# A decoder's first stage on eight cores: unread products at its two idle ends, beta products in two places, and weight loads with semaphores of their own

## The chip, the cores and the metric

The kernel runs on the 8 cores of one Trainium2 chip, two dies of four cores. Each core works on its own and no core waits for another. The metric is the device time in microseconds (us) of the slowest core.

## The reference, cut to what matters

The program is a two-layer decoder over x (4 sequences of 1024 rows of 256) with a context of 77 rows per sequence. Each of its six parts ends in a layer norm. The change touches the beginning of the first part, an attention by the delta rule:

```python
q = silu(dw_causal_conv(x @ Wq, conv_q_w))
k = silu(dw_causal_conv(x @ Wk, conv_k_w))
v = silu(dw_causal_conv(x @ Wv, conv_v_w))
beta = sigmoid(x @ Wb)
delta_out, _ = delta_rule_chunkwise(q, k, v, beta)
mid_out = dw_causal_conv(v, mid_w)
...
x = layernorm(x + attention(x))
x = layernorm(x + cross_attention(x, ctx))
...
```

`dw_causal_conv` is a filter along the rows, of 4 taps per column for q, k and v and of 25 taps for `mid_out`. Wq, Wk and Wv are 256 by 256, Wb is 256 by 4.

## The kernel before, in words

Each core takes half of one sequence: 512 rows of its own, and the 512 rows ahead of them (the prefix; zeros for a first half). Everything is float32. The work is written as blocks, one after another, in which each engine has its instructions in a fixed order written out by hand; engines meet by semaphores within a block and at a barrier at its end. A product of the source (`pe.matmul`) in float32 is two matmul instructions in the profile; a transpose on PE ("turn") is one. Lines in the profile are those of the helper that issued the instruction.

The first block, from L370, does this.

- SP issues the loads (L202): the identity, the prefix of x in four pieces (`xb`), Wk and Wv (both counted on `kv_in`), the own rows of x (`xa`), Wq, and then constants and weights for later. GpSimd issues Wb, the three 4-tap filters and mid_w, all five counted on `conv_in`; then it zeroes some buffers and, once `conv_in` is full, builds 25 diagonal tap matrices from mid_w (L397).
- PE turns the prefix (`turns[0]`, eight instructions, L281); ACT (L286) and DVE (L290) copy the two halves out of PSUM. Then come ten projections of 512 columns, `project`, four instructions each (L404), numbered 0 to 9: 0 to 3 are k and v of the prefix, 4 to 7 v and k of the own rows, 8 and 9 q of the own rows. The own rows are turned (`turns[1]`) between projections 1 and 2. Ahead of projection 6 stand the beta products of the prefix and of the own rows, `betas`, 16 instructions of 4 columns each (L410). Ahead of projection 8 stand eight instructions of 3 columns, the tails of q's filter (L438).
- ACT takes each projection out of PSUM twice (`take`: once plain, L459, and once scaled by the filter's last tap, L460), takes the betas through tanh (L448), and applies silu to what DVE has filtered (L454). Its `take(0)` waits for `conv_in`.
- DVE copies its half of each turn and filters the projections in pairs, three further taps each, six instructions per pair (`conv`, L493). A pair waits for both of its takes. Between the third and the fourth pair DVE works out beta and its root, ten short instructions.

At the barrier the next block begins: PE turns k (L668, 16 instructions) and q (L676, 8), makes the first four of 25 tap products (L693, 8 instructions), and turns k back once DVE has normalised it (L702). Much later, in the value bank stage, lines L2181 and L2188 are products of 256 columns, 128 instructions each.

```python
for i in range(n_pre, len(jobs)):
    if i == betas_at:
        pe.wait_ge(conv_in, 16 * len(conv_loads))
        betas(0, xpT)
        betas(1, xT)
    ...
    project(i, xT)
```

Of the kernel before, what the change touches and what calls it, by code (L numbers as in the profile page):

```python
# [23 lines left out]
P = 128  # L24
# [3 lines left out]
D = 256  # L28
ND = D // P
L = 1024  # L30
G = L // HALVES
# [41 lines left out]
BLK = 16  # L73
QD = 32
OWN_TAPS = 16
KEEP_ROUTER = 2
BROW = MEM - 1 + G

# [44 lines left out]
def decoder(nc, A, out):  # L123
    ctx = ExitStack()
    with ctx:
# [3 lines left out]
        def sem(name, sems=None):  # L129
            s = nc.semaphore(name)  # L130
            if sems is None:
                return ctx.enter_context(s)
            sems.append(sems[0].enter_context(s))
            return sems[-1]

        PS = ctx.enter_context(nc.psum_tensor("PS", [P, 8, 512], F32))
# [31 lines left out]
        def chunks(a):  # L168
            return a.rearrange("(c p) n -> p c n", p=P)
# [10 lines left out]
        def db(name, shape, dt=F32):  # L180
            return sb(name, shape, dt, delta_only)
# [3 lines left out]
        wqkv = db("wqkv", [P, ND, 3 * D])  # L185
        wbeta = db("wbeta", [P, ND, H])
        convw = db("convw", [P, 3 * ND, KQ])
        localw = db("localw", [P, ND, KL])
        midw = db("midw", [P, ND, KM])

        pool_step, act_step, dve_step = sem("pool_step"), sem("act_step"), sem("dve_step")

        ident_in, prefix_in, kv_in, x_in, q_in, conv_in, delta_in, rest_in = (sem(n) for n in (
            "ident_in", "prefix_in", "kv_in", "x_in", "q_in", "conv_in", "delta_in", "rest_in"))
        ctx_in, late_in, bank_in, x_out = sem("ctx_in"), sem("late_in"), sem("bank_in"), sem("x_out")
        ywkv_in, tern_in, gram_in = sem("ywkv_in"), sem("ternary_in"), sem("gram_in")

# [3 lines left out]
        def load(eng, dst, src, done):  # L201
            eng.dma_start(dst, src, allow_slow_non_contiguous=True).then_inc(done, 16)  # L202

        def tiles(a):
            return a.rearrange("(b p) d -> p b d", p=P)

        conv_loads = [(wbeta[:, :, :], chunks(A["L0_attn_Wb"]))]
        conv_loads += [(convw[:, 2 * i:2 * i + 2, :], chunks(A[n])) for i, n in
                       enumerate(("L0_attn_conv_q_w", "L0_attn_conv_k_w", "L0_attn_conv_v_w"))]
        conv_loads += [(midw[:, :, :], chunks(A["L0_attn_mid_w"]))]  # L210
        delta_loads = [
            (pairs[:, :, :], A["c_pairs"]), (maskI[:, :], A["c_maskI"]),
            (localw[:, :, :], chunks(A["L0_attn_local_w"])), (halves[:, :], A["c_halves"]),
# [15 lines left out]
        lsem = sem  # L229


        lsem = sem
# [81 lines left out]
        def delta_attention(sems):  # L314
# [3 lines left out]
            with st:  # L318
# [3 lines left out]
                def lsem(n):  # L322
                    return sem(n, sems)
# [27 lines left out]
                with sA:  # L351
                    xpT = sb("xpT", [P, ND, G], F32, sA)
                    accq, accs = sb("accq", [P, ND, G], F32, sA), sb("acckv", [P, 2 * ND, 2 * G], F32, sA)
                    rawq, raws = sb("rawq", [P, ND, KQ - 1 + G], F32, sA), sb("rawkv", [P, 2 * ND, KQ - 1 + 2 * G], F32, sA)
                    proj_b, tanh_b, proj, copied, convd, tails, tails_c = (lsem(n) for n in (
                        "proj_beta", "tanh_beta", "proj", "proj_copied", "conv_done", "q_tails", "q_tails_copied"))
                    turns = Turn("x_prefix", xb, xpT, 6, sems), Turn("x_own", xa, xT, 4, sems)
                    betas_at = 2 * (ND + 1)

                    jobs = [(o, own) for own, os in ((0, range(ND, 3 * ND)), (1, (2, 3, 4, 5, 0, 1))) for o in os]  # L360
                    n_pre = 2 * ND
# [8 lines left out]
                    with nc.Block() as block:  # L370
                        @block.sync
                        def _(sp):
                            load(sp, ident[:, :], A["c_ident"], ident_in)
                            for b in range(NB):
                                load(sp, xb[:, b, :], A["x"][b * P:(b + 1) * P, :], prefix_in)
                            for i, n in ((1, "L0_attn_Wk"), (2, "L0_attn_Wv")):
                                load(sp, wqkv[:, :, i * D:(i + 1) * D], chunks(A[n]), kv_in)
                            load(sp, xa[:, :, :], tiles(A["x"][G:2 * G, :]), x_in)
                            load(sp, wqkv[:, :, 0:D], chunks(A["L0_attn_Wq"]), q_in)
                            for dst, src in delta_loads + router_loads:  # L380
                                load(sp, dst, src, delta_in)
                            for dst, src in ctx_loads:
                                load(sp, dst, src, ctx_in)

                        @block.gpsimd
                        def _(pool):
                            for dst, src in conv_loads:
                                load(pool, dst, src, conv_in)
                            do = Steps(pool, pool_step, counts)
                            do(pool.memset(S[:, :, :, :], 0.0), lag=1)  # L390
                            do(pool.memset(W_pre[:, :, :], 0.0), lag=1)
                            do(pool.memset(O4[:, :, 2, :], 0.0), lag=1)
                            pool.wait_ge(ident_in, 16)
                            do(pool.memset(T_pre[:, :, :], 0.0), lag=1)
                            pool.wait_ge(conv_in, 16 * len(conv_loads))
                            for k in range(KM):
                                do(pool.tensor_scalar(tap_of(k), ident[:, :], midw[:, 0, k:k + 1], None, ALU.mult), lag=1)  # L397

                        @block.tensor
                        def _(pe):  # L400
                            def project(i, src):
                                o = jobs[i][0]
                                for c in range(ND):
                                    m = pe.matmul(PS[:, bank_of[i], :], wqkv[:, c, o * P:(o + 1) * P], src[:, c, :], start=c == 0, stop=c == ND - 1)  # L404
                                m.then_inc(proj, 1)

                            def betas(own, src):
                                for b in range(NB):
                                    for c in range(ND):
                                        m = pe.matmul(PS[:, 6 + own, b * H:(b + 1) * H], src[:, c, b * P:(b + 1) * P], wbeta[:, c, :], start=c == 0, stop=c == ND - 1)  # L410
                                m.then_inc(proj_b, 1)

                            pe.wait_ge(ident_in, 16)
                            pe.wait_ge(prefix_in, 16 * NB)
                            turns[0].pe(pe)
                            turns[0].wait(pe)
                            pe.wait_ge(kv_in, 32)
                            project(0, xpT)
                            project(1, xpT)
                            pe.wait_ge(x_in, 16)  # L420
                            turns[1].pe(pe)
                            project(2, xpT)
                            project(3, xpT)
                            turns[1].wait(pe)
                            for i in range(n_pre, len(jobs)):
                                if i == betas_at:
                                    pe.wait_ge(conv_in, 16 * len(conv_loads))
                                    betas(0, xpT)
                                    betas(1, xT)
                                if bank_of[i] < n_pre:  # L430
                                    pe.wait_ge(copied, 2 * bank_of[i] + 2)
                                if i == n_pre + 4:

                                    pe.wait_ge(q_in, 16)
                                    pe.wait_ge(tanh_b, 2)
                                    for o in range(ND):
                                        for c in range(ND):
                                            m = pe.matmul(PS[:, 6, o * H:o * H + KQ - 1], wqkv[:, c, o * P:(o + 1) * P], xpT[:, c, G - KQ + 1:G], start=c == 0, stop=c == ND - 1)  # L438
                                    m.then_inc(tails, 1)
                                project(i, xT)  # L440

                        @block.scalar
                        def _(act):
                            do = Steps(act, act_step, counts)

                            def take_beta(own):
                                act.wait_ge(proj_b, own + 1)
                                do(act.activation(beta[:, passes(own)[0]:passes(own)[-1] + 1, :].rearrange("p b h -> p (b h)"), PS[:, 6 + own, 0:NB * H], ACT.Tanh, scale=0.5), tanh_b, lag=1)  # L448
# [17 lines left out]
                            take(0)  # L466
                            take(1)
                            turns[1].act(act, do)
                            for i in range(2, betas_at):
                                take(i)  # L470
                            take_beta(0)
                            take_beta(1)
                            table_for(act, do, ACT.Silu)
                            for i in range(betas_at, len(jobs)):
# [9 lines left out]
                        @block.vector  # L484
                        def _(dve):
                            do = Steps(dve, dve_step, counts)
                            do(dve.memset(raws[:, :, 0:KQ - 1], 0.0))

                            def conv(i):
# [2238 lines left out]
```

## Time and profile before

| | us |
|---|---|
| median of 3 runs | 485.24 |
| lowest, highest | 484.74, 485.77 |
| the profiled execution | 488.17 |
| its span on core 3, the slowest | 486.3 |
| PE busy on core 3 | 402.4 (83%) |
| DVE busy | 312.7 (64%) |
| ACT busy | 216.6 (45%) |
| GpSimd (POOL) busy | 69.5 (14%) |

The span runs from the first to the last instruction of a core; the execution's own time is a little longer. A line of the timeline gives the start of a merged run of instructions, its length, the engine, the line of the kernel and the operation, the output and inputs with their sizes, how many instructions were merged, and in brackets how long the engine sat idle before it and what released it. "PEclk" is the granted clock of TensorE, in which 1.00 stands for 2.4 GHz and 0.50 for 1.2 GHz.

### The profile page before, as it was taken

The page shows a single profiled execution, that of the slowest core. Times are in us where ns is not written, and L with a number is a line of the kernel's source. Part 1 is how long each engine was busy: PE and PEld are TensorE (multiplying, and loading weights), DVE is VectorE, ACT ScalarE, POOL GpSimd, SP SyncE. Part 2 cuts the span into 40 slices and gives each one's busy share as a digit, 9 for nine tenths or more (in the row PEclk, how much of TensorE's full clock was granted, in tenths as well). Part 3 has the DMA queues.
Part 4 walks back from the last instruction along what each step waited for, and adds up shares of the span by engine and source line. Part 5 has one row for each costly group of instructions (what it writes and reads, how often), then busy time and mean ns, then how long its engine had stood idle before and what let it go on. Part 6 is the DMA issues. An engine that isn't in the chain of part 4 may idle for free.

```text
span 486.3 us, 6760 instructions; the slowest of 8 cores (478.5 to 486.3 us)
## 1 busy us (share of the span) xinstructions
PE 402.4 (83%) x2209; PEld 309.4 (64%) x2209; DVE 312.7 (64%) x854; ACT 216.6 (45%) x602; POOL 69.5 (14%) x88
## 2 busy tenths in 40 slices
PE   2994998969889999489897888889999987995940
PEld 1463656869777479355685367678888876883520
DVE  0586894867997975635678988465604325586757
ACT  1566328765633343242783843122223375971200
POOL 7950114421009200001000000000000000002000
PEclk9987999999999978878799999999999797998575
DMA  7630000000004156570000314000000000000001
GB/s 167 167 128 3 0 1 1 1 2 1 1 9 164 24 125 184 97 207 0 3 0 1 127 46 146 30 1 0 1 0 1 0 2 1 0 2 0 1 0 43
DMA packets 22851, 20.51 MB, mean 42 GB/s; under 512 B 10523, under 2 KB 21304, under 8 KB 22304
## 3 DMA queue, kind: packets, MB, share of 16 engines
q1 hardware_dynamic: 22656, 20.04, 14.7%
q0 software_dynamic: 160, 0.04, 0.3%
q8 instruction: 17, 0.28, 0.2%
q14 instruction: 18, 0.15, 0.1%
HBM read 19.51 MB, written 0.56 MB: 41 GB/s over the span
## 4 chain that ended last, share of the span: by engine, by line
PE 34%; DVE 14%; ACT 6%; issue 3%; ACTq 0%; DVEq 0%
PE PS L2181 6%; PE PS L2188 6%; PE PS L1709 5%; PE PS L1691 3%; PE PS L2269 2%; PE PS L2145 2%; ACT sc L1719 2%; PE PS L2646 2%; DVE sc L1755 1%; PE PS L2261 1%; PE PS L302 1%; PE PS L1822 1%; PE PS L1700 1%; PE PS L1984 1%; PE PS L2159 1%
## 5 line engine op out<-in xcount | busy, mean ns | idle before, releaser
L2181 PE MATMUL PS<-bias,bk 128*128 128x256 f32 x128 | 33.4, 386 | 1.5 <-ACT bias L308 1.5
L2188 PE MATMUL PS<-bv,xvw 128*128 128x256 f32 x128 | 33.0, 383 | 0.0
L2222 ACT ACTIVATE xvw<-PS 128x256 f32<-128x256 f32 x32 | 12.3, 384 | 41.7 <-PE PS L2181 41.6
L1719 ACT ACTIVATE sc<-PS,minus_max,rq 128x78 f32<-128x78 f32 x64 | 25.7, 433 | 5.4 <-DVE minus_max L1748 5.3
L2538 POOL TENSOR_TENSOR resid<-xa,bet 128x512 f32<-128x512 f32 x2 | 2.5, 1266 | 177.6 <-DVE xa L260 177.6
L2181 PEld LDWEIGHTS PS<-bias,bk 128*128 128x128 f32 x128 | 24.3, 192 | 5.2 <-ACT bias L308 2.0
L2188 PEld LDWEIGHTS PS<-bv,xvw 128*128 128x128 f32 x128 | 24.6, 192 | 3.5
L1709 PE MATMUL PS<-xvw,pT 128*128 128x256 f32 x80 | 21.1, 421 | 0.2 <-ACT pT L1727 0.2
L1709 PE MATMUL PS<-O,pT 128*128 128x256 f32 x80 | 18.9, 388 | 0.2 <-ACT pT L1727 0.2
L1709 PEld LDWEIGHTS PS<-xvw,pT 128*128 128x128 f32 x80 | 16.4, 211 | 3.6 <-issue 1.2
L493 DVE SCALAR_TENSOR_TENSOR acckv<-rawkv,convw,acckv 128x512 f32<-128x512 f32 x24 | 17.8, 813 | 1.3 <-ACT acckv L460 1.3
L1158 DVE SCALAR_TENSOR_TENSOR branch<-ywq,midw,branch 128x512 f32<-128x512 f32 x24 | 18.3, 762 | 0.3
L1691 PE MATMUL PS<-O,hidden 128*128 128x160 f32 x64 | 15.0, 406 | 3.1 <-ACT spare L1722 2.3
L1709 PEld LDWEIGHTS PS<-O,pT 128*128 128x128 f32 x80 | 15.4, 197 | 2.3 <-issue 0.4
L308 ACT ACTIVATE xT<-PS 128x512 f32<-128x512 f32 x8 | 4.8, 598 | 26.7 <-PE PS L302 26.7
L2269 PE MATMUL PS<-xT,ywq 128*128 128x256 f32 x64 | 15.3, 387 | 1.5 <-ACT xT L308 1.5
L2231 DVE TENSOR_TENSOR xb<-xa,PS 128x512 f32<-128x512 f32 x2 | 1.4, 689 | 22.8 <-PE PS L2188 22.8
L1691 PEld LDWEIGHTS PS<-O,hidden 128*128 128x128 f32 x64 | 13.5, 270 | 3.9 <-ACT spare L1722 2.9
L1719 ACT ACTIVATE sc<-sc,minus_max 128x77 f32<-128x77 f32 x32 | 11.0, 347 | 11.1 <-DVE minus_max L1741 10.9
L1727 ACT ACTIVATE pT<-PS 128x512 f32<-128x512 f32 (+1 forms) x24 | 11.1, 526 | 8.2 <-PE PS L1700 8.0
L1743 DVE TENSOR_REDUCE score_max<-PS 128x8 f32<-128x624 f32 (+1 forms) x12 | 9.7, 805 | 7.7 <-PE PS L1691 7.5
L693 PE MATMUL PS<-ywq,T_own 128*128 128x512 f32 x32 | 14.5, 595 | 0.0
(486 smaller groups left out, 1035.2 us busy)
## 6 DMA issues: line engine op xcount, KB each, us to landing
bk<-in_L_xattn_Wkv SPq DMA_DIRECT2D x1, 2048.0 KB
bv<-in_L_attn_k SPq DMA_DIRECT2D x1, 2048.0 KB, 12.6
bk<-in_L_attn_kT SPq DMA_DIRECT2D x1, 2048.0 KB, 8.9
bv<-in_L_attn_v SPq DMA_DIRECT2D x1, 2048.0 KB, 10.3
bias<-biasrow SPq DMA_DIRECT2D x16, 77.0 KB, 5.2
ywq<-in_L_ffn_w1T SPq DMA_DIRECT2D x1, 1024.0 KB, 6.5
ywo<-in_L_ffn_w2T SPq DMA_DIRECT2D x1, 1024.0 KB, 9.2
ywq<-in_L_xattn_Wq SPq DMA_DIRECT2D x1, 1024.0 KB, 9.9
```

Source lines behind the costliest of these rows:

```text
L493: do(dve.scalar_tensor_tensor(acc_of(o, own), raw_of(o, own, k), convw[:, o, k:k + 1], acc_of(o, own), ALU.mult, ALU.add), convd if k == K ...
L693: m = pe.matmul(PS[:, TAP_BANK, :], tap_of(k), window(0, k, KM), start=k == 0, stop=k == KM - 1)
L1158: do(dve.scalar_tensor_tensor(dst, v, by, dst, ALU.mult, ALU.add), br_r if job == len(taps) - 1 else None, lag=0 if same else 1)
L1691: m = pe.matmul(PS[:, bank, first * KP:(first + 2) * KP], lhs, rhs, start=True, stop=True)
L1709: m = pe.matmul(PS[:, 7, 0:D], pT[:, k, :], self.valued[:, k, :], start=k == 0, stop=k == KC - 1)
L1719: do(act.activation(sc[:, b % 2, s, 0:self.keys], src, ACT.Exp, bias=nm[:, b % 2, s:s + 1], scale=1.0 if self.rq is None else self.rq[:, b ...
L1727: do(act.activation(pT[:, ks[0]:ks[-1] + 1, :].rearrange("p k i -> p (k i)"), PS[:, 4 + n, 0:len(ks) * P], ACT.Copy), self.copied, lag=1)
L2145: pe.matmul(PS[:, bank, :], ident[:, :], fb1[:, 0:512], start=True, stop=True)
L2181: m = pe.matmul(PS[:, 4 + k % 2, 0:W], bk[:, c, n * P:(n + 1) * P], xsT[:, c, half * W:(half + 1) * W], start=c == 0, stop=c == ND - 1)
L2188: m = pe.matmul(PS[:, 6 * half + i, 0:D], gl[:, k % 3, i * P:(i + 1) * P], bv[:, n, :], start=n == 0, stop=n == BC - 1)
L2222: do(act.activation(gl[:, k % 3, :], PS[:, 4 + k % 2, 0:W], ACT.Gelu), b_g)
L2269: m = pe.matmul(PS[:, base + 1 + j % 3, o % 2 * W:(o % 2 + 1) * W], ywq[:, c, o * P:(o + 1) * P], xT[:, c, half * W:(half + 1) * W], start ...
```

## The change

A tile `warm` of zeros, 128 by 512, is new; DVE zeroes it first of all. PE multiplies it by itself 5 times (ten instructions) before it waits for anything else, into PSUM bank 0, and 6 times (twelve instructions) after its last projection, into bank 7. Nobody reads these products. Wk and Wv get a semaphore each: projections 0 and 1 wait for Wk, and the wait for Wv stands behind the turns of the own rows. mid_w leaves `conv_in` for a semaphore of its own, for which only GpSimd waits; it is still issued fifth on GpSimd's queue. The beta products of the prefix move from ahead of projection 6 to right behind projection 3, with the wait for `conv_in` ahead of them; those of the own rows stay. ACT's `take_beta(0)` moves from behind `take(5)` to behind `take(3)`.

```diff
+WARM_START = 5
+KEEP_CONV = 6
...
+        warm = db("warm", [P, G])
...
-        conv_loads += [(midw[:, :, :], chunks(A["L0_attn_mid_w"]))]
...
-                            for i, n in ((1, "L0_attn_Wk"), (2, "L0_attn_Wv")):
-                                load(sp, wqkv[:, :, i * D:(i + 1) * D], chunks(A[n]), kv_in)
+                            load(sp, wqkv[:, :, D:2 * D], chunks(A["L0_attn_Wk"]), k_in)
+                            load(sp, wqkv[:, :, 2 * D:3 * D], chunks(A["L0_attn_Wv"]), v_in)
...
                             for dst, src in conv_loads:
                                 load(pool, dst, src, conv_in)
+                            load(pool, midw[:, :, :], chunks(A["L0_attn_mid_w"]), mid_in)
...
-                            pool.wait_ge(conv_in, 16 * len(conv_loads))
+                            pool.wait_ge(mid_in, 16)
...
+                            pe.wait_ge(warm_r, 1)
+                            for _ in range(WARM_START):
+                                pe.matmul(PS[:, 0, :], warm[:, 0:P], warm[:, :], start=True, stop=True)
                             pe.wait_ge(ident_in, 16)
                             pe.wait_ge(prefix_in, 16 * NB)
                             turns[0].pe(pe)
                             turns[0].wait(pe)
-                            pe.wait_ge(kv_in, 32)
+                            pe.wait_ge(k_in, 16)
                             project(0, xpT)
                             project(1, xpT)
                             pe.wait_ge(x_in, 16)
                             turns[1].pe(pe)
+                            pe.wait_ge(v_in, 16)
                             project(2, xpT)
                             project(3, xpT)
+                            pe.wait_ge(conv_in, 16 * len(conv_loads))
+                            betas(0, xpT)
                             turns[1].wait(pe)
                             for i in range(n_pre, len(jobs)):
                                 if i == betas_at:
-                                    pe.wait_ge(conv_in, 16 * len(conv_loads))
-                                    betas(0, xpT)
                                     betas(1, xT)
...
                                 project(i, xT)
+                            for _ in range(KEEP_CONV):
+                                pe.matmul(PS[:, 7, :], warm[:, 0:P], warm[:, :], start=True, stop=True)
...
                             turns[1].act(act, do)
-                            for i in range(2, betas_at):
+                            take(2)
+                            take(3)
+                            take_beta(0)
+                            for i in range(n_pre, betas_at):
                                 take(i)
-                            take_beta(0)
                             take_beta(1)
...
+                            do(dve.memset(warm[:, :], 0.0), warm_r)
                             do(dve.memset(raws[:, :, 0:KQ - 1], 0.0))
```

## Rows read from the trace of the kernel before

**Rows 1.** Spans and mean granted clock of the cores.
```profile
core 0: 485.1 us, clock 0.906
...
core 3: 486.3 us, clock 0.901
...
core 7: 479.2 us, clock 0.919
```

**Rows 2.** Timeline of PE on core 3, first stage and start of the next.
```profile
8.29 1.94 PE L281 MATMUL PS<-ident,xb 128*128 128x128 f32 x8 [8.29 <-DMA xb<-in_x]
11.14 5.56 PE L404 MATMUL PS<-xpT,wqkv 128*128 128x512 f32 x8 [0.91 <-DVE xpT L290]
...
24.28 2.10 PE L410 MATMUL PS<-wbeta,xpT 128*128 128x4 f32 x16
...
28.37 5.38 PE L404 MATMUL PS<-xT,wqkv 128*128 128x512 f32 x8
33.59 0.95 PE L438 MATMUL PS<-xpT,wqkv 128*128 128x3 f32 x8
34.40 3.68 PE L404 MATMUL PS<-xT,wqkv 128*128 128x512 f32 x8
45.17 3.65 PE L668 MATMUL PS<-ident,kT 128*128 128x128 f32 x16 [7.09 <-PEq L370]
48.62 1.27 PE L676 MATMUL PS<-ident,qT 128*128 128x128 f32 x8
49.73 3.60 PE L693 MATMUL PS<-ywq,T_own 128*128 128x512 f32 x8
53.16 1.04 PE L702 MATMUL PS<-ident,kt 128*128 128x128 f32 x8
```

**Rows 3.** Timeline of PE on core 0, the same stretch.
```profile
28.72 3.68 PE L404 MATMUL PS<-xT,wqkv 128*128 128x512 f32 x8
...
43.81 3.64 PE L668 MATMUL PS<-ident,kT 128*128 128x128 f32 x16 [7.08 <-PEq L370]
```

**Rows 4.** Timeline of PE on core 7, the same stretch.
```profile
6.30 1.94 PE L281 MATMUL PS<-ident,xb 128*128 128x128 f32 x8 [6.30 <-DMA xb<-in_x]
10.00 6.74 PE L404 MATMUL PS<-xpT,wqkv 128*128 128x512 f32 x8 [1.76 <-DMA wqkv<-in_L_attn_Wv]
...
43.03 3.65 PE L668 MATMUL PS<-ident,kT 128*128 128x128 f32 x16 [7.22 <-PEq L370]
```

**Rows 5.** Windows on core 3: five engines' busy times, PEclk, DMA share, GB/s.
```profile
47.00:49.00 2.00, 2.00 (x11) 2.00 (x10) 1.64 (x4) 2.00 (x5) 0.00 (x0) 0.50 0.00 0
49.00:51.00 2.00, 2.00 (x11) 1.30 (x10) 1.76 (x9) 2.00 (x5) 0.00 (x0) 0.98 0.00 0
```

**Rows 6.** Timeline of DVE on core 3, first stage.
```profile
0.82 0.07 DVE L487 MEMSET rawkv<- 128x12 f32 x1 [0.82 <-PEq L2723]
...
17.68 0.69 DVE L290 COPY xT<-PS 128x512 f32<-128x512 f32 x1 [6.64 <-PE PS L281]
18.41 13.72 DVE L493 SCALAR_TENSOR_TENSOR acckv<-rawkv,convw,acckv 128x512 f32<-128x512 f32 x18
...
35.42 4.06 DVE L493 SCALAR_TENSOR_TENSOR acckv<-rawkv,convw,acckv 128x512 f32<-128x512 f32 x6 [1.31 <-ACT acckv L460]
40.08 4.06 DVE L493 SCALAR_TENSOR_TENSOR accq<-rawq,convw,accq 128x512 f32<-128x512 f32 x6 [0.60 <-ACT accq L460]
```

**Rows 7.** Issue and landing of the own rows of x on core 3.
```profile
4.04 0.47 SPq L202 DMA_DIRECT2D xa<-in_x  x1
...
xa<-in_x SPq DMA_DIRECT2D x1, 512.0 KB, 8.5
```

**Rows 8.** Timeline of ACT on core 3, the sixth projection's second copy.
```profile
25.04 0.68 ACT L460 ACTIVATE acckv<-PS,convw 128x512 f32<-128x512 f32 x1
```

**Rows 9.** Timeline of PE on core 3, groups of four in the value bank stage.
```profile
346.10 1.03 PE L2188 MATMUL PS<-bv,xvw 128*128 128x256 f32 x4
...
347.95 1.22 PE L2188 MATMUL PS<-bv,xvw 128*128 128x256 f32 x4
```

More of the change, by code:

```diff
@@ L189, in decoder @@
         midw = db("midw", [P, ND, KM])
+        warm = db("warm", [P, G])
         pool_step, act_step, dve_step = sem("pool_step"), sem("act_step"), sem("dve_step")
-        ident_in, prefix_in, kv_in, x_in, q_in, conv_in, delta_in, rest_in = (sem(n) for n in (
-            "ident_in", "prefix_in", "kv_in", "x_in", "q_in", "conv_in", "delta_in", "rest_in"))
+        ident_in, prefix_in, k_in, v_in, x_in, q_in, conv_in, mid_in, delta_in, rest_in = (sem(n) for n in (
+            "ident_in", "prefix_in", "wk_in", "wv_in", "x_in", "q_in", "conv_in", "mid_in", "delta_in", "rest_in"))
         ctx_in, late_in, bank_in, x_out = sem("ctx_in"), sem("late_in"), sem("bank_in"), sem("x_out")
@@ L354, in delta_attention @@
                     rawq, raws = sb("rawq", [P, ND, KQ - 1 + G], F32, sA), sb("rawkv", [P, 2 * ND, KQ - 1 + 2 * G], F32, sA)
-                    proj_b, tanh_b, proj, copied, convd, tails, tails_c = (lsem(n) for n in (
-                        "proj_beta", "tanh_beta", "proj", "proj_copied", "conv_done", "q_tails", "q_tails_copied"))
+                    proj_b, tanh_b, proj, copied, convd, tails, tails_c, warm_r = (lsem(n) for n in (
+                        "proj_beta", "tanh_beta", "proj", "proj_copied", "conv_done", "q_tails", "q_tails_copied", "warm_zeroed"))
                     turns = Turn("x_prefix", xb, xpT, 6, sems), Turn("x_own", xa, xT, 4, sems)
```

## The prediction, made before the changed kernel was run

> **What bounds the kernel now.** I read the cores first. Time is that of the slowest core, and cores 0 and 3 end last, at 485.1 and 486.3 us; core 7 is 6 to 7 us shorter [rows 1]. No core waits for another, so whatever a core gains ahead of its last stages moves its end, and the two late cores are the ones to work out.
>
> Next the lines of PE, DVE and ACT over the first stage, which ends at a barrier where PE starts the turns of k: 45.17 on core 3 [rows 2], 43.81 on core 0 [rows 3], 43.03 on core 7 [rows 4]. The reader should see three things.
>
> First, PE is not slow by its work but by its level. Eight product instructions take 6.74 us early on core 7 [rows 4] and 3.68 late on core 3 [rows 2], 0.84 against 0.46 each. The windows name the levels: the turns of k at the barrier take 3.65 for 16, 0.23 each, and the granted clock there is 0.50, 1.2 of 2.4 GHz; at 53.16 eight turns take 1.04, 0.13 each [rows 2, 5]. PE does nothing until x lands at 8.29, so its turns and most of its first products run at the low level; after some 4 us of narrow beta products (16 of 2.10, then 16 more) it falls again, for eight products that take 5.38; and in the 7.09 us before the barrier it falls a third time [rows 2].
>
> Second, DVE closes the stage. Its filter work starts at 18.41 and then has only two waits, 1.31 and 0.60, both for ACT copies that wait for PE's slow products; it ends at 40.08 + 4.06 = 44.14, and PE passes the barrier 1.03 later [rows 2, 6]. So the seam is set by when DVE may start and by those two waits.
>
> Third, DVE may start once x of the core's own rows has been turned and copied (17.68 + 0.69), and these turns stand in PE's order behind the first two projections [rows 2, 6].
>
> **The change part by part,** on core 3.
>
> *Five unread products at the start.* A product of 512 float32 columns is two instructions, so ten. They wait for a zeroing of 512 columns on DVE; that costs between 0.07 (12 columns) and 0.69 (a copy of 512) [rows 6]; I take 0.5, near the copy, so PE starts at 0.82 + 0.5 + 0.1 = 1.4. Nothing else on DVE or PE is due before 8 us. When does the level rise? At the seam it rose about 3.9 us after the turns began (0.50 until 49, 0.98 after) [rows 2, 5]; on core 7 all eight products from 10.00 were slow, so over 6.7 us [rows 4]. With a rise r after the start, ten products at 0.84 or half of it end at 1.4 + r + (8.4 - r)/2: 7.6 for 3.9, 9.0 for 6.7. I take the middle, 8.3, which is when x lands on core 3. On core 7, where x landed at 6.30 [rows 4], the turns start 2 us later than now; I charge that to a core with 7 us in hand.
>
> Then with PE at the full level: turns 1.04 (as those at 53.16) and the 0.91 that the first product waited for DVE's copy give 10.25; eight products 3.68, whose last 0.16 lies beside what follows (28.37 + 5.38 against 33.59), 13.8; turns of x 1.04, 14.8; the copy and its gaps, 0.83, so DVE starts its filters at **15.6, 2.8 us earlier** [rows 2, 6]. Own x was issued at 4.04 and took 8.5 [rows 7], so it is there by 13.0 and doesn't bind.
>
> *Weight loads on semaphores of their own.* The issue order on both queues stays, so no transfer moves. On core 7 PE waited for Wv before its first product [rows 4]; on core 3 it waited for the DVE copy [rows 2], so there it is worth nothing, covered by that copy. mid_w, issued last on GpSimd's queue, no longer holds ACT's first copy, which would otherwise be late next as PE gets earlier. PE's new wait for the filter weights ahead of the first beta products stands before projections 4 to 9 and the tails; ACT passes the same wait ahead of its first copy, so it is free.
>
> *Beta products in two places.* Sixteen instructions go ahead of own-x projections; the others stay. PE's order then gives: turns end at 14.8, two projections 18.3, betas 20.3, two projections 23.8, and ACT's last copy is done 1.44 after (24.28 to 25.04 + 0.68 now) [rows 2, 8], 25.2. DVE reaches that pair at 15.6 + 12 x 0.76 = 24.8 (18 took 13.72 [rows 6]): a new wait of 0.4. ACT gets the first beta copy ahead of its fifth copy; queued behind it are that copy and DVE's third pair, and the 0.4 holds this. In return the narrow products stand in two runs of 2 us, not one of over 4. On core 0, where the level stayed up, the next eight took 3.68 [rows 3]; with that, the waits of 1.31 and 0.60 go. By the same counting ACT copies are done ahead of DVE's fourth and fifth pairs; late next is DVE itself.
>
> Sum to the seam: DVE's work is 44.14 - 18.41 - 1.91 = 23.8, so 15.6 + 23.8 + 0.4 + 1.03 = 40.8: **core 3 gains 4.4, core 0 gains 3.0** (from 43.81; its start can't be earlier than the products' end either). GpSimd's tap building runs beside more of DVE's filters than now; core 3's 0.76 was measured beside it, so it is in the sum.
>
> *Six unread products at the end.* By the order above PE is at 25.8 after the second betas, at 29.3 after two projections, at 30.2 after the tails (0.95 [rows 2]), at 33.8 after the last two. Twelve instructions at 0.44 end at 39.1, before 40.8: nothing waits for them, since DVE covers them. At the low level they would take 10.1 and end at 43.9, 3.1 late. They leave a gap of 1.7 in place of 7.09. Then 24 turns at 1.04/8 = 0.13 and eight tap products bring PE to the turning back of k in 3.1 + 3.5 = 6.6, where it now takes 53.16 - 45.17 = 7.99 [rows 2]. The gain lies between 0.4 (only the first four turns shortened, if DVE's factors bind) and 1.4; I take **1.3**, as the turns at 53.16 start right where the taps end [rows 2].
>
> A rule of the Trainium skill speaks against this part. The row first: 3.65 and 1.27 are spent on turns alone until 49.73, and the granted clock in 49 to 51 is 0.98 [rows 2, 5], so turns did bring the level up. "TensorE: Matmul & The Clock Gate", Part 4, says of PE transposes that the full clock doesn't engage for them; by it the seam would lose instead of winning. The trace does not agree with the page; what the mechanism would cost is the third rival.
>
> Sum: core 3 gains 4.4 + 1.3 = 5.7 to 480.6, core 0 4.3 to 480.8. The slowest falls by 5.5. But what follows the seam is 441.1 on core 3 and 436.2 on core 7 [rows 1, 2, 4], a spread not tied to the seam, so which core is last is open; I take the mean of the two gains, **5.0**. The profiled execution took 488.17, 1.9 over its span and 0.6% over the median of 485.24; the same 5.0 off the median gives **480.2**.
>
> **The rivals.**
> 1. *The gap at the seam still drops the level.* For: it fell inside the 7.09 before [rows 2, 5]. Against: 1.7 is a quarter of that. Gain 3.7, **481.5**. Chance 0.12.
> 2. *Products of zeros do not raise the level.* No row has any. Then ten of them at 0.84 hold PE to 9.8, 1.5 later than x on core 3, with turns and first products as slow as now: the filters start at 19.9. Core 3 wins back the waits, 1.9 - 0.4; core 0, whose eight products after the betas were fast [rows 3], has none to win and ends at 485.1 + 1.5. The slowest goes from 486.3 to 486.6, so **485.5**, no change. Chance 0.06.
> 3. *Turns lower the level.* At the seam 24 turns follow a gap, and eight taps would run at 0.84, 6.7 in place of 3.5, so PE reaches 53.16's turns after 9.8, 1.8 later than now. Gain 3.7 - 1.8 = 1.9, **483.3**. The rows speak against it, the page above for it. Chance 0.05.
> 4. *The cores close up and slow each other's dense stage.* Now the seams lie 2 us apart on the three cores shown; the unread products hold early cores to 8.3, so all pass it near 40.8, and more of them run the value bank's products (L2181, L2188) at once. On core 3 some groups of four there take 1.22 in place of 1.03 [rows 9]. Core 3 has 64 such groups (twice 128 products); at 0.19 each the change turns slower from 27 groups on, and with 40 the time is 485.2 - 5.0 + 7.6 = **487.8**. For: the longer groups exist. Against: they are few now, and the cores' stages between the seam and that one differ by several us, which a closer seam doesn't remove. Chance 0.07.
>
> **How the numbers follow.** The forecast has 0.70, with a range of its own of 478.0 to 482.2: 2.2 down for core 3's full 5.7 (0.7) and a share of the later spread (1.5 of its 5), 2.0 up for products that end at 9.0 (0.7), a seam gain of 0.4 (0.9) and another late core (0.4). The first rival lies inside; the third is taken in: **477.8 to 483.4**, which holds the forecast's case, the first and the third, 0.87 less the tails. About 0.2%, 1.0 us, is what a measurement can tell from no change. Faster: the forecast, the first and the third rival, 0.87; same: the second, 0.06; slower: the fourth, 0.07.
>
> **What would show it.** In the profile after: product spacing of about 0.43 from the first projection; DVE's filters starting near 15.6 without waits over 0.5; the seam near 40.8 on every core (products hold early cores to 8.3, so they close up); the turns of k in 2.1, not 3.65, and 6.6 from seam to turning back. Wrong if the first products still take 0.84, if the last unread product ends after DVE's last filter, or if the seam moves by 4 and the end doesn't.

## The result, and the profile after

The changed kernel takes 480.93 us (median of 9 runs, 480.3 to 482.3) against 485.25 (10 runs) beside it: a ratio of 0.9906, interval 0.989 to 0.9922, some 4.3 us less. The profiled execution took 483.2, with 481.4 of span on core 0, now the slowest. Comparisons leave out executions in which a die ran disturbed; on the chips of the experiments these were many, so some kernels below have no ratio, or one comparable execution, and are read by stage, on cores that were not disturbed there.

The cores after, to set beside [rows 1]:

```profile
core 0: 481.4 us, clock 0.909
...
core 3: 472.8 us, clock 0.932
...
core 7: 477.6 us, clock 0.920
```

Core 0 has gained 3.7, core 3 13.5, core 7 only 1.6. So the cores have to be read in two parts, up to the barrier and behind it. PE's timeline on core 0, for the part that [rows 3] and [rows 2] show of before:

```profile
1.46 7.10 PE L418 MATMUL PS<-warm 128*128 128x512 f32 x10 [1.46 <-DVE warm L498]
8.40 1.04 PE L283 MATMUL PS<-ident,xb 128*128 128x128 f32 x8
10.34 3.67 PE L407 MATMUL PS<-xpT,wqkv 128*128 128x512 f32 x8 [0.91 <-ACT xpT L288]
...
18.16 1.84 PE L413 MATMUL PS<-wbeta,xpT 128*128 128x4 f32 x16
19.86 3.68 PE L407 MATMUL PS<-xT,wqkv 128*128 128x512 f32 x8
23.38 1.84 PE L413 MATMUL PS<-wbeta,xT 128*128 128x4 f32 x16
25.08 3.68 PE L407 MATMUL PS<-xT,wqkv 128*128 128x512 f32 x8
...
32.92 5.31 PE L449 MATMUL PS<-warm 128*128 128x512 f32 x12
40.51 3.44 PE L680 MATMUL PS<-ident,kT 128*128 128x128 f32 x16 [2.27 <-PEq L372]
...
48.26 1.03 PE L714 MATMUL PS<-ident,kt 128*128 128x128 f32 x8
```

Every projection now runs at the full level: eight instructions take 3.67 from the first on, where core 7 of before needed 6.74 [rows 4], and the eight behind the second betas take 3.68, where core 3 needed 5.38 [rows 2]. The ten unread products take 7.10, less than ten at 0.84 would, so the level rises among them, and the turns of x follow without a gap. But the turns of k at the barrier still take 3.44 here, against 3.64 before [rows 3]. On core 3 the same two groups read differently:

```profile
31.93 5.31 PE L449 MATMUL PS<-warm 128*128 128x512 f32 x12
39.74 1.94 PE L680 MATMUL PS<-ident,kT 128*128 128x128 f32 x16 [2.50 <-PEq L372]
41.51 1.04 PE L688 MATMUL PS<-ident,qT 128*128 128x128 f32 x8
42.39 3.60 PE L705 MATMUL PS<-ywq,T_own 128*128 128x512 f32 x8
45.83 1.04 PE L714 MATMUL PS<-ident,kt 128*128 128x128 f32 x8
```

There the level held, and PE turns k back 6.09 us after the barrier; on core 0 it is 7.75, where it was 8.02 before. The windows of core 0 show the level fall after the barrier, not in the gap ahead of it:

```profile
38.00:40.00 2.00, 0.24 (x1) 0.00 (x0) 1.48 (x3) 1.06 (x2) 0.00 (x0) 1.00 0.00 0
40.00:42.00 2.00, 1.50 (x8) 1.53 (x9) 0.00 (x0) 0.78 (x3) 0.00 (x0) 0.69 0.01 4
42.00:44.00 2.00, 2.00 (x12) 2.00 (x11) 1.59 (x4) 2.00 (x6) 0.00 (x0) 0.50 0.00 0
44.00:46.00 2.00, 2.00 (x11) 1.39 (x10) 1.76 (x9) 2.00 (x5) 0.00 (x0) 0.96 0.00 0
```

A mean of 0.69 over two us is 0.62 of them at 0.50, so it fell at 40.8, with the turns already running. DVE on core 0, for [rows 6]:

```profile
0.92 0.48 DVE L498 MEMSET warm<- 128x512 f32 x1 [0.92 <-PEq L2735]
...
15.72 13.83 DVE L505 SCALAR_TENSOR_TENSOR acckv<-rawkv,convw,acckv 128x512 f32<-128x512 f32 x18
...
31.45 4.05 DVE L505 SCALAR_TENSOR_TENSOR acckv<-rawkv,convw,acckv 128x512 f32<-128x512 f32 x6
35.42 4.05 DVE L505 SCALAR_TENSOR_TENSOR accq<-rawq,convw,accq 128x512 f32<-128x512 f32 x6
```

The filters start at 15.72 and nothing in brackets follows any of the three groups: DVE has no wait left. From here to the barrier it is DVE's own work.

The means over the eight cores of one profile each, worked out from the timelines and the spans (seam is the first turn of k, back the first turning back of k; the last column is the span less back):

```
kernel                    filters start   seam    back    span   rest
before                            18.4    44.1    52.3   481.5  429.1
changed                           15.5    40.5    47.6   476.4  428.8
no start products (e9)            18.8    43.3    50.0   479.1  429.0
betas together (e4)               15.4    41.5    49.0   476.6  427.6
no end products (e7)              15.6    40.6    48.7   476.6  427.9
eight at the end (e5)             16.0    40.9    47.0   475.5  428.6
twelve at the end (e6)            15.6    43.5    49.6   479.0  429.3
loads joint again (e8)            15.5    40.5    47.2   475.0  427.8
start products alone (e11)        16.7    43.4    51.6   480.5  428.9
```

The mean span fell by 5.0: 3.7 up to the seam, 1.1 from there to back, 0.3 in all that follows. The rest stays between 427.6 and 429.3 whatever stands ahead of it. What a single core has there varies far more (433.1 on core 3 and 440.9 on core 0 from the seam on), and that decides which core is last. It also changes from one execution to the next: in ten of the changed kernel six different cores are last, in eight of the kernel before (beside the first experiments) five.

The profiles are one execution each. Over all comparable executions, the mean span of the cores is 476.5 for the changed kernel (ten), 477.6 with the betas together (three), 476.2 with the loads joint (five), 475.7 with eight at the end (six), 479.0 with twelve (eight) and 479.4 with the start products alone (six); for the kernel before it is 481.3 to 481.8 on the three chips of the experiments, so a difference of 0.5 between two kernels says little.

### The profile page after: what moved, and what is told of

Read it like the earlier page. It is cut to its first block, busy times and chain, and to the rows that moved or that the text cites. A ratio compares the mean times of both kernels' runs of the same rounds, so it can differ in the third digit from the quotient of the medians.

```text
span 481.4 us, 6804 instructions; the slowest of 8 cores (472.8 to 481.4 us)
## 1 busy us (share of the span) xinstructions
PE 408.4 (85%) x2229; PEld 311.6 (65%) x2231; DVE 313.1 (65%) x855; ACT 216.3 (45%) x602; POOL 69.6 (14%) x88
## 4 chain that ended last, share of the span: by engine, by line
PE 35%; DVE 14%; ACT 6%; issue 3%; ACTq 0%; DVEq 0%
PE PS L2193 6%; PE PS L2200 6%; PE PS L1721 5%; PE PS L1703 3%; PE PS L2281 2%; PE PS L2157 2%; ACT sc L1731 2%; PE PS L2658 2%; DVE sc L1767 1%; PE PS L2273 1%; PE PS L304 1%; PE PS L1712 1%; PE PS L1834 1%; PE PS L1996 1%; PE PS L2171 1%
## 5 line engine op out<-in xcount | busy, mean ns | idle before, releaser
L2193 PE MATMUL PS<-bias,bk 128*128 128x256 f32 x128 | 33.2, 385 | 1.5 <-ACT bias L310 1.5
L2234 ACT ACTIVATE xvw<-PS 128x256 f32<-128x256 f32 x32 | 12.3, 383 | 41.7 <-PE PS L2193 41.6
L2193 PEld LDWEIGHTS PS<-bias,bk 128*128 128x128 f32 x128 | 24.3, 192 | 5.2 <-ACT bias L310 2.0
L1721 PE MATMUL PS<-O,pT 128*128 128x256 f32 x80 | 18.8, 387 | 0.2 <-ACT pT L1739 0.2
L1170 DVE SCALAR_TENSOR_TENSOR branch<-ywq,midw,branch 128x512 f32<-128x512 f32 x24 | 18.6, 776 | 0.3
```

What stands on the lines that cost most here:

```text
L1170: do(dve.scalar_tensor_tensor(dst, v, by, dst, ALU.mult, ALU.add), br_r if job == len(taps) - 1 else None, lag=0 if same else 1)
L1721: m = pe.matmul(PS[:, 7, 0:D], pT[:, k, :], self.valued[:, k, :], start=k == 0, stop=k == KC - 1)
L2193: m = pe.matmul(PS[:, 4 + k % 2, 0:W], bk[:, c, n * P:(n + 1) * P], xsT[:, c, half * W:(half + 1) * W], start=c == 0, stop=c == ND - 1)
L2234: do(act.activation(gl[:, k % 3, :], PS[:, 4 + k % 2, 0:W], ACT.Gelu), b_g)
```

## The experiments

**The changed kernel again,** twice, as a base, with no edit.

> The changed kernel itself, as the base for the runs beside it. Both theories: 480.9 us (480.3 to 482.3), DVE's filters starting 14.7 to 16.2, the seam (first turn of k) at 39.7 to 41.1 on every core, turns of k in 1.94 on some cores and about 3.4 on others.

> The changed kernel itself again, as the base for these runs. Both theories: filters start at 15.5 in the mean, seam at 40.5, turning back of k 6.1 to 8.0 after it, mean span 476.4, time 480.9.

Neither gave a ratio. Six cores of the two profiles can be read up to the seam; they start their filters at 14.9 to 16.2 and pass the seam at 39.8 to 41.0, as expected, but for two, core 2 of the first and core 6 of the second. There x landed late, 2.2 and 1.9 us after the unread products had ended, the first eight products took 5.15 and 5.37, and the filters began at 18.5 and 18.6.

**Without the start products,** twice.

```diff
-                            pe.wait_ge(warm_r, 1)
-                            for _ in range(WARM_START):
-                                pe.matmul(PS[:, 0, :], warm[:, 0:P], warm[:, :], start=True, stop=True)
...
+                            pe.wait_ge(warm_r, 1)
                             for _ in range(KEEP_CONV):
```

> The five unread products at the start left out, all else as changed. Theory (they win by having the level up when x lands): first eight products at 0.84 again, DVE's filters start 17.0 to 18.5 on core 0 in place of 15.7, seam 2 to 3 us later on every core, time about 483.4. Rival (the order of the waits and loads did it, not the level): first products as in the changed kernel's times, seam within 0.5, time 480.9.

> The five unread products at the start left out, looked at again. Theory (the level at x's landing is worth 2 us of DVE's start): first eight products in 5.2 to 6.7, DVE's filters start at 17.8 in the mean of the cores in place of 15.5, seam at 42.3 in the mean in place of 40.5, so the mean span 1.8 longer than the changed kernel's 476.4, time of the slowest 482 to 483.5. Rival (the start is worth nothing since later stages take it back): 480.9.

PE on core 0 of the second:

```profile
9.52 1.94 PE L282 MATMUL PS<-ident,xb 128*128 128x128 f32 x8 [9.52 <-DMA xb<-in_x]
12.37 6.40 PE L406 MATMUL PS<-xpT,wqkv 128*128 128x512 f32 x8 [0.91 <-issue]
```

The low level is back in the turns and the first products on every core (5.66 to 6.40 for eight). This is read from the spacing: the clock rows show 1.00 from the start of a profile, here too, until the first change that they record. The filters start at 18.8 in the mean, the seam is at 43.3, the mean span 2.6 longer than the changed kernel's. The one comparable execution took 485.46, as long as the kernel before and over the 482 to 483.5 that I had put down; its last core is core 0, on which x landed at 9.52. The first run, read on six cores, has the seam at 42.3, but not 2 to 3 later on every core: where x landed by 6.4 it is at 41.0 and 41.1, within what the changed kernel has. x landed at 8.1 in the mean of the second run and at 7.5 in the first and in the kernel before, so part of the second's 2.8 at the seam is x's. With 1.8 to 2.8 the level at x's landing is still the largest part of the 3.7, and the rival falls.

**Start products alone,** the kernel before with nothing else of the change.

```diff
+WARM_START = 5
...
+        warm = db("warm", [P, G])
...
+                            pe.wait_ge(warm_r, 1)
+                            for _ in range(WARM_START):
+                                pe.matmul(PS[:, 0, :], warm[:, 0:P], warm[:, :], start=True, stop=True)
                             pe.wait_ge(ident_in, 16)
...
+                            do(dve.memset(warm[:, :], 0.0), warm_r)
```

> The kernel before with nothing but the five unread products at the start. Theory (the start's share is the largest): filters start at 15.6 in the mean in place of 18.4, the level falls after the betas on most cores so that their seam lies 26.2 after the filters' start, 41.7 in the mean, turns of k in 3.4 to 3.65, turning back 8.1 after the seam; mean span 479.0, time 482.0 to 483.5. Rival (without the split betas the fall after them takes the gain): seam over 43, time 484 to 485.

Ratio 0.9962 (0.9933 to 0.9991), 483.4 us by it: the theory's time, but the rival's seam, 43.4 in place of 41.7. On all eight cores the level falls after the betas; core 0 shows the worst form:

```profile
22.04 1.84 PE L412 MATMUL PS<-wbeta,xpT 128*128 128x4 f32 x16
23.75 2.80 PE L412 MATMUL PS<-wbeta,xT 128*128 128x4 f32 x16
26.41 6.16 PE L406 MATMUL PS<-xT,wqkv 128*128 128x512 f32 x8
```

DVE then waits 1.73 and 0.87 ahead of its fourth and fifth pairs, and the seam lies 27.8 after the filters' start. So it does on cores 4 and 7; on the other five it is the 26.2 that I had put down for most. On cores 3 and 6 the first products waited for Wv as well, the level fell in that gap, and the filters started 3 us late. So in this profile more than half of what the start products win at the filters (1.8 in the mean) is gone at the seam (0.7). The six comparable executions keep more: 2.4 in the mean span, 479.4 against 481.8 for the kernel before beside them, where the profiled one has 480.5. With some 1.0 each for the betas and the end products, below, that comes near the whole change's 5.0, so it isn't shown that the parts fail to add up.

**Betas in one place,** all else as changed: the move of the prefix's beta products and of `take_beta(0)` undone.

```diff
-                            pe.wait_ge(conv_in, 16 * len(conv_loads))
-                            betas(0, xpT)
                             turns[1].wait(pe)
...
                                 if i == betas_at:
+                                    pe.wait_ge(conv_in, 16 * len(conv_loads))
+                                    betas(0, xpT)
                                     betas(1, xT)
...
-                            take(2)
-                            take(3)
+                            for i in range(2, betas_at):
+                                take(i)
                             take_beta(0)
-                            for i in range(n_pre, betas_at):
-                                take(i)
```

> Both beta products ahead of projection 6 again, all else as changed. Theory (4 us of narrow products drop the level on some cores): on several cores the next eight products take over 5 us, DVE waits 1 to 2 us ahead of its fourth and fifth pairs there, seam 1 to 2 us later on those cores and the same on the others, time 481 to 483. Rival (the split only moves work): products 3.68 on all cores, seam within 0.3, time 480.9.

```profile
20.64 1.84 PE L413 MATMUL PS<-wbeta,xpT 128*128 128x4 f32 x16
22.34 1.93 PE L413 MATMUL PS<-wbeta,xT 128*128 128x4 f32 x16
24.13 5.38 PE L407 MATMUL PS<-xT,wqkv 128*128 128x512 f32 x8
```

That is core 0. On six of eight cores the next eight products took 5.38 or 6.15 and DVE waited; there the seam lies 26.2 to 27.8 after the filters' start, on the other two 24.9 and 25.0, as on all cores of the changed kernel (24.8 to 25.1). In the mean the seam is 1.0 later, and over the three comparable executions the mean span is 1.1 longer than the changed kernel's. The ratio of 0.9908 (0.9884 to 0.9932), of the slowest core alone, can't tell that from none.

**Loads joint again:** Wk and Wv on one semaphore, mid_w counted with the filters.

```diff
-                            load(sp, wqkv[:, :, 2 * D:3 * D], chunks(A["L0_attn_Wv"]), v_in)
+                            load(sp, wqkv[:, :, 2 * D:3 * D], chunks(A["L0_attn_Wv"]), k_in)
...
-                            pe.wait_ge(k_in, 16)
+                            pe.wait_ge(k_in, 32)
...
-                            pe.wait_ge(v_in, 16)
...
```

> Wk and Wv on one semaphore again, mid_w counted with the filters again, all else as changed. Theory (Wv lands 10.5 to 11.2, after the first product could start at 9.4 to 10.8): the first product starts 0.3 to 1.5 later on most cores, released by Wv, and ACT's first copy waits for mid_w at 12 to 13; DVE's filters start 0.3 to 1.2 later, seam likewise; time 480.9 to 482. Rival (covered by the copy of the turned prefix, as forecast for core 3): filters start as in the changed kernel, time 480.9.

Only cores 2 and 3 waited for Wv. Core 3's first product was released by it, 0.3 later than by the copy:

```profile
10.19 3.67 PE L407 MATMUL PS<-xpT,wqkv 128*128 128x512 f32 x8 [1.18 <-DMA wqkv<-in_L_attn_Wv]
```

Seam 40.5 in the mean, ratio 0.9915 (0.9887 to 0.9943): worth nothing in this run. Where Wv lands later, as on two cores of the start products alone, it may be worth more; no run here shows that for the whole change.

**Without the end products,** twice.

```diff
-                            for _ in range(KEEP_CONV):
-                                pe.matmul(PS[:, 7, :], warm[:, 0:P], warm[:, :], start=True, stop=True)
```

> The six unread products at the end left out, all else as changed. Theory (they hold the level only where it does not fall between their end and the turns, so they win 1.9 on three cores and 0.3 on the others): seam unchanged at 39.7 to 41.1, turns of k in 3.6 on all eight cores, seam to turning back of k 8.0 on all, time of the slowest core up by 0.3 to 1.0, 481.2 to 481.9. Rival (the forecast's 1.3 on every core): 482.2 and more.

> The six unread products at the end left out, looked at again. Theory: seam at 39.7 to 41.1, turns of k in 3.4 to 3.65 on every core, seam to turning back of k 7.8 to 8.0, time 481.2 to 481.9. Rival (1.3 on every core, as forecast): 482.2 and more.

The first run can't be read at the seam on any core. The second, core 0:

```profile
40.45 3.56 PE L677 MATMUL PS<-ident,kT 128*128 128x128 f32 x16 [7.55 <-PEq L371]
43.84 1.04 PE L685 MATMUL PS<-ident,qT 128*128 128x128 f32 x8
...
48.15 1.03 PE L711 MATMUL PS<-ident,kt 128*128 128x128 f32 x8
```

The seam hasn't moved (40.6), the turns of k take 3.51 to 3.65 on all eight cores, and from seam to back it is 7.65 to 9.0, 8.1 in the mean against 7.1. The end products are worth 1.0 there. The one comparable execution took 480.18, so in the time of the slowest core that is not to be seen.

**Eight in place of six at the end.**

```diff
-KEEP_CONV = 6
+KEEP_CONV = 8
```

> Eight unread products at the end in place of six (16 instructions). Theory (the level falls 2.5 to 4 us after the last product unless dense work follows, so a shorter gap saves more cores): the last one ends at about 40.0 on core 0, gap to the seam 0.5 in place of 2.3, seam unchanged within 0.3, turns of k in 1.94 on at least six cores in place of three, seam to turning back of k 6.1 there, time 0.5 to 1.5 under the changed kernel, 479.5 to 480.4. Rival (turns alone let the level fall whatever stands ahead of them): turns slow on as many cores as with six, time 480.9.

```profile
32.92 7.03 PE L449 MATMUL PS<-warm 128*128 128x512 f32 x16
40.79 1.94 PE L680 MATMUL PS<-ident,kT 128*128 128x128 f32 x16 [0.85 <-PEq L372]
42.57 1.04 PE L688 MATMUL PS<-ident,qT 128*128 128x128 f32 x8
...
46.88 1.04 PE L714 MATMUL PS<-ident,kt 128*128 128x128 f32 x8
```

This is core 1, on which six had let the level fall. Now the turns run at the full level on all eight cores, and back comes 6.1 after the seam on each. The rival falls: it is not so that turns lose the level whatever stands ahead of them. Eight products leave a shorter gap (0.3 to 0.8) and also run longer (7.03 for 5.31); no run here sets the two apart. The ratio, 0.9906 (0.9876 to 0.9936), is that of the changed kernel all the same; the mean span is 0.9 shorter, although core 4 lost 2.5 at its start to a late x:

```profile
1.46 6.10 PE L418 MATMUL PS<-warm 128*128 128x512 f32 x10 [1.46 <-DVE warm L498]
9.54 1.06 PE L283 MATMUL PS<-ident,xb 128*128 128x128 f32 x8 [1.98 <-DMA xb<-in_x]
11.51 5.32 PE L407 MATMUL PS<-xpT,wqkv 128*128 128x512 f32 x8 [0.91 <-ACT xpT L288]
```

**Twelve at the end.**

```diff
-KEEP_CONV = 6
+KEEP_CONV = 12
```

> Twelve unread products at the end (24 instructions), meant to outlast DVE. Theory (they cost nothing only because DVE's filters end later): the last ends at about 43.5, the seam follows it at 43.6 to 43.8, 3 us later than with six, turns of k in 1.94 on all cores, turning back of k 6.1 after the seam, so 1.5 to 3 us later than with six; time 482.4 to 484. Rival (PE need not have finished at the barrier): seam at 40.5, time as with six or less.

```profile
32.20 10.46 PE L449 MATMUL PS<-warm 128*128 128x512 f32 x24
42.96 1.94 PE L680 MATMUL PS<-ident,kT 128*128 128x128 f32 x16 [0.30 <-PEq L372]
```

On core 2 the last product ends at 42.66 and the seam follows 0.30 later; DVE had been done at 39.13. The mean seam is 43.5, 3.0 later than with six, and the ratio 0.9958 (0.9933 to 0.9983), some 2.5 us worse than the changed kernel's: the cover that DVE gives is finite, and a delay of the seam does reach the end.

**Four at the start, eight at the end.**

```diff
-WARM_START = 5
-KEEP_CONV = 6
+WARM_START = 4
+KEEP_CONV = 8
```

> Four unread products at the start and eight at the end. Theory (the start products end up to 0.9 after x has landed on most cores, and hold its turns back): they end 0.4 to 0.9 earlier, DVE's filters start 0.2 to 0.9 earlier, 15.0 in the mean, seam 40.1, turning back of k 6.1 after it on all cores, mean span 475, time 479.5 to 481. Rival (the level then has not risen, or falls again in the gap before x lands): filters start later than 15.5, first products partly at 0.84, time 481 to 482.5.

No ratio. The filters start at 15.4 in the mean, 0.2 earlier, within what x's landing varies by (6.8 to 9.6 in the last run without start products). On most cores x now lands after the unread products have ended. The gaps before x are up to 1.2 here, and the first products still took 3.67 on every core. So whether four are better stays open. On the four cores that can be read at the seam the eight end products held the level, as above.

## The prediction against the runs, step by step

*The start.* Forecast: the level up when x lands, filters at 15.6 on core 3, 2.8 earlier. Measured: 15.5 in the mean of the cores, 2.9 earlier, and 14.7 on core 3, where x was there by 7.4 and not at 8.3; that core's extra 0.9 is luck. The products ended between 7.6 and 9.0, the ends that I had worked out. Shown by the runs without them.

*The betas.* Forecast: the two waits of DVE go, and a new one of 0.4 comes. They went on every core; the new one did not come. I had ACT's sixth projection done 0.4 late, but DVE reaches that pair at 24.9, and ACT was done with it at 24.8. Worth 1.0 in the mean seam by itself.

*The loads.* Forecast at nothing, and so measured.

*The seam.* Forecast 40.8 on every core; measured 39.7 to 41.1. Core 0 gained 3.3 for 3.0, core 3 5.4 for 4.4.

*The end products* are the step that was mis-sized. I took 1.3 on each core, with the level held across a gap of 1.7. On core 0 PE was done 0.9 earlier than I had counted and the seam came only 0.3 earlier, so the gap was 2.3 (up to 2.6 on others), and the level held on three cores only: 1.9 on core 3, 0.3 on core 0, 1.1 in the mean. So the first rival came true on five cores, though later than it said, during the turns. Where the level held, the step was worth more than the 1.4 that I had as the most: the turns and taps took 6.1 and not 6.6, as the 24 turns took 2.65 (39.74 to 42.39 on core 3) and not 3.1. With eight products it is 2.1 in the mean. That 1.1 came out close to my 1.3 is luck: too many cores and too little on each.

*The whole.* 5.0 forecast; the mean span fell by 5.0, the time of the slowest core by 4.3. I had named as open which core is last; in the profiled execution core 0, with the smaller gain at the seam and the low level at the turns, stayed slow. But I worked out cores 0 and 3 because one execution had them last, and in others it is other cores. Of core 3's 13.5, 7.3 came ahead of the turning back and 6.2 behind it, which the change leaves as it was. So that the mean of my two cores' gains meets the mean span's 5.0 is in part luck, since a wait of 0.4 that didn't come and the two errors at the end products offset each other.

*The other rivals.* Products of zeros do raise the level (ten in 6.1 to 7.5, not 8.4). The dense stage was not slowed: the mean of its 128 products in L2193, 385 ns, is that of L2181 before, 386.

*Turns and the level.* Without the end products PE on core 0 did nothing but turns from 40.45 to 44.7, after 7.55 of idle time. The 16 of k took 3.56, the eight of q behind them 1.04, and the granted clock went from 0.50 to 1.00:

```profile
40.00:42.00 2.00, 1.55 (x8) 1.59 (x9) 0.00 (x0) 0.57 (x2) 0.00 (x0) 0.50 0.05 12
42.00:44.00 2.00, 2.00 (x12) 2.00 (x11) 1.48 (x3) 2.00 (x6) 0.00 (x0) 0.55 0.00 0
44.00:46.00 2.00, 2.00 (x12) 1.28 (x10) 1.73 (x10) 2.00 (x6) 0.00 (x0) 1.00 0.00 0
```

So turns brought the level up there. "TensorE: Matmul & The Clock Gate" of the Trainium skill, Part 4, says that the full clock doesn't engage for PE transposes. The trace does not agree with that. Yet on core 0 of the changed kernel the level fell with turns running (0.69, then 0.50), so they did not hold it either, and these runs leave open what decides between the two.

## What to carry to other kernels

Fill PE's idle time ahead of a stage with unread products only as far as another engine's work covers them, and let them end close to the real work: eight here held the level on all twelve cores that can be read at the seam, six on 23 of 44 such cores over all profiles that have them, and twelve cost 2.5 us. Look for the next stretch of narrow products before counting the gain, as the start products alone gave 0.4% and the whole change 0.9%. When the slowest core's time can't tell parts of 1 us, compare the means of a stage's marks over all cores.

## What the runs showed of the hardware that I had not expected

The level fell while PE was turning: on core 0 at 40.8, 2.5 us after the last unread product and 0.3 after the first turn; the three cores on which it held had gaps of 2.4 to 2.5, no shorter than the others' 2.3 to 2.6. Over all profiles with six at the end, cores that held it had gaps of 1.9 to 2.7 and cores that lost it 1.9 to 2.6, so at this length the gap does not say which core keeps it; with gaps of 0.3 to 1.0 (eight or twelve products) none lost it. Where x lands varies from run to run and core to core, from 6.3 to 9.7 us, and when it was 2 us behind the unread products, the turns still ran at the full level (1.06 for eight) and the products behind them did not (5.32).
